# Score operands as pairs of fp16 values in three attention layers

### Which function is being tuned?

```python
q = l2norm(q) * q_scale          # L0, L3; in L2: q = q * 64 ** -0.5
k = l2norm(k) * k_scale          # L0, L3 only; one key head for 16 query heads
sim = einsum('bhid,bjd->bhij', q, k) * 8.0      # L2: without the 8.0
sim = sim + attn_bias            # a table of relative positions in L0, L3; a full input in L2
sim = where(causal, neg, sim)
sim = where(mask, sim, neg)      # a mask over the keys
attn = softmax(sim)
out = einsum('bhij,bjd->bhid', attn, v)
out = ln(out @ Wout, g_out)
```

### Which lines change?

Queries and keys are split into fp16 halves. Each is scaled by a power of two before the split (256 and 1 in L0 and L3, 1/8 and 8 in L2), and the product of the scales is taken out where the bias is added; the table of L0 and L3 is scaled alike. The mask no longer rides on one row: the 64 rows under the high half of the queries hold the constant 2^15 and the 64 rows under the low half of the keys hold the mask times 2^15, so the second product has 128 rows. Turned queries stand in PSUM and in DRAM as fp16. Sixteen heads then fit two PSUM banks, and each bank is emptied by one copy where there were two. In L2 all eight pairs of heads have a place of their own on the chip in place of four.

```diff
-    k_f32 = q2[:, :, :].bitcast(F32).rearrange("p a (t n) -> p a t n", n=P)
+    Q_SCALE, K_SCALE = (COSINE_Q, COSINE_K) if cosine else (PLAIN_Q, PLAIN_K)
...
-    tr_ps = ps("tr_ps", [P, H // 4, ONE_BANK])
+    tr_ps = ps("tr_ps", [P, 2, ONE_BANK])
+    tr16 = tr_ps[:, :, :].bitcast(F16)
...
-            pool.memset(q2[DH:DH + 1, :, :].bitcast(F32), 1.0).then_inc(ones_made, 1)
+            pool.memset(q2[DH:P, :, :], MASK).then_inc(ones_made, 1)
...
-                v.tensor_copy(k_halves[:, 1, :, DH:DH + 1], maskf[:, :].unsqueeze(2))
+                v.tensor_copy(k_halves[:, 1, :, DH:P], spread(maskf[:, :], P - DH))
...
-                v.tensor_tensor(QR[:, t % 2, :, DH:P], qn[:, t % 2, :, :], QRf[:, t % 2, :, 0:DH], ALU.subtract).then_inc(q_lo, 1)
+                v.scalar_tensor_tensor(out=QR[:, t % 2, :, DH:P], in0=qn[:, t % 2, :, :], scalar=Q_SCALE,
+                                       in1=QR[:, t % 2, :, 0:DH], op0=ALU.mult, op1=ALU.subtract).then_inc(q_lo, 1)
...
-                a.activation(QR[:, t % 2, :, 0:DH], qn[:, t % 2, :, :], ACT.Copy).then_inc(q_hi, 1)
+                a.activation(QR[:, t % 2, :, 0:DH], qn[:, t % 2, :, :], ACT.Copy, scale=Q_SCALE).then_inc(q_hi, 1)
...
-                for n in range(2):
-                    g = 2 * n
-                    a.wait_ge(turned[0], 2 + t * GROUPS // 2 + n + 1)
...
+                a.activation(q1[:, :, at(t, P)], heads[:, 0:2, :], ACT.Copy)
+                a.activation(q2[0:DH, :, at(t, P)], heads[0:DH, 0:2, :], ACT.Copy)
+                a.activation(qTs[t % 2][:, 0:HALF, :], heads, ACT.Copy).then_inc(emptied[0], 1)
...
-                for g in range(GROUPS):
-
-                    pe.wait_ge(emptied[g % 2], 2 + max(0, (t - 1) * GROUPS // 2 + g // 2 + 1))
-                    for n in range(4):
-                        last = pe.transpose(tr_ps[:, g, at(n, P)], QRf[:, t % 2, 4 * g + n, :], ident[:, :])
-                    last.then_inc(turned[g % 2], 1)
+                for g in range(2):
+                    pe.wait_ge(emptied[g], 1 + t)
+                    for n in range(HALF):
+                        last = pe.transpose(tr16[:, g, at(n, P)], QR[:, t % 2, HALF * g + n, :], ident16[:, :])
+                    last.then_inc(turned[g], 1)
...
-    q2 = [first_q[1][0:DH + 1, b, 0:RQ * P] for b in range(2)]
+    q2 = [first_q[1][:, b, 0:RQ * P] for b in range(2)]
+    unscale = 1.0 / (COSINE_Q * COSINE_K) if cosine else -1.0
...
-                                       scale=1.0 if cosine else -1.0, scalar=NS[:, u, r:r + 1], op0=ALU.add,
+                                       scale=unscale, scalar=NS[:, u, r:r + 1], op0=ALU.add,
...
-            "K1": sb("K1", [P, B * S], F32R), "K2": sb("K2", [DH + 1, B * S], F32R),
+            "K1": sb("K1", [P, B * S], F16), "K2": sb("K2", [P, B * S], F16),
...
-        qT_dram = nc.dram_tensor("qT", (H, P, S), F32, kind="Internal").ap()
+        qT_dram = nc.dram_tensor("qT", (H, P, S), F16, kind="Internal").ap()
...
-                first_q = [held.enter_context(nc.sbuf_tensor(f"{L}_first_q{n}", [P, 2, S], F32R)) for n in range(2)]
+                first_q = [held.enter_context(nc.sbuf_tensor(f"{L}_first_q{n}", [P, 2, S], F16)) for n in range(2)]
```

More of the change, by code:

```diff
@@ L54 @@
 P_SCALE = float(2 ** 15)
+MASK = float(2 ** 15)
+COSINE_Q, COSINE_K = float(2 ** 8), 1.0
+PLAIN_Q, PLAIN_K = 0.125, 8.0
 V_SCALE = float(2 ** 14)
@@ L297, in _ @@
             link(last)
+            v.wait_ge(zeroed, 2)
+            v.tensor_copy(keep["ident16"][:, :], ident[:, :])
             v.wait_ge(vec_turned, 1)
@@ L532, in project @@
         null_raw = sb("null_raw", [P, 2, H])
[L533 to L539, removed]
+        xT_k = sb("xT_k", [P, KD, NT * P])
+        QR = xT_k[:, :, :].bitcast(F16).rearrange("p a (h n) -> p a h n", n=P)
+        qTs = [keep["O"][:, n, :].bitcast(F16).rearrange("p (h n) -> p h n", n=P) for n in range(2)]
         q_product, q_taken, sq_ready, ss_ready, nrm_ready, qn_ready, q_hi, q_lo, null_sum, chain = (
@@ L545, in project @@
         xT_k = xT
-        pair_hi, pair_lo = ([keep["O"][:, PAIR_DEPTH * half + n, :].bitcast(F32R) for n in range(PAIR_DEPTH)]
+        pair_hi, pair_lo = ([keep["O"][:, j, :].bitcast(F16)[:, half * S:(half + 1) * S] for j in range(PAIRS)]
                             for half in range(2))
@@ L569, in _ @@
                     for bank in range(2):
-                        sp.wait_ge(emptied[bank], 2 + (t + 1) * GROUPS // 2)
+                        sp.wait_ge(emptied[bank], 1 + (t + 1))
                     sp.dma_start(qT_dram[:, :, at(t, P)].rearrange("h p n -> p h n"), qTs[t % 2]).then_inc(q_stored[t % 2], 16)
@@ L576, in _ @@
                         for bank in range(2):
-                            sp.wait_ge(emptied[bank], 2)
+                            sp.wait_ge(emptied[bank], 1)
                     for ready, at_row, half in ((pair_split, 0, pair_hi), (pair_lo_ready, DH, pair_lo)):
@@ L580, in _ @@
                         for n in range(2):
-                            rows = half[j % PAIR_DEPTH][n * DH:(n + 1) * DH, :].bitcast(F32)
+                            rows = half[j][n * DH:(n + 1) * DH, :]
                             if j > 0:
-                                sp.dma_start(qT_dram[2 * j + n, at_row:at_row + DH, :], rows).then_inc(q_stored[j % PAIR_DEPTH], 16)
+                                sp.dma_start(qT_dram[2 * j + n, at_row:at_row + DH, :], rows).then_inc(q_stored[0], 16)
                                 continue
-                            sp.dma_start(q1[at_row:at_row + DH, n, :].bitcast(F32), rows).then_inc(first_in, 16)
+                            sp.dma_start(q1[at_row:at_row + DH, n, :], rows).then_inc(first_in, 16)
                             if half is pair_hi:
-                                sp.dma_start(q2[0:DH, n, :].bitcast(F32), rows).then_inc(first_in, 16)
+                                sp.dma_start(q2[0:DH, n, :], rows).then_inc(first_in, 16)
                     load_second(sp, j)
@@ L594, in _ @@
             for bank in range(2):
-                pool.wait_ge(emptied[bank], 2)
-            pool.memset(q2[DH:DH + 1, :, :].bitcast(F32), 1.0).then_inc(ones_made, 1)
+                pool.wait_ge(emptied[bank], 1)
+            pool.memset(q2[DH:P, :, :], MASK).then_inc(ones_made, 1)
         @block.vector
@@ L654, in keys @@
                 v.tensor_tensor(k_raw[:, :, :], k_raw[:, :, :], repeat(kf[:, :], NT), ALU.mult).then_inc(k_ready, 1)
-                v.tensor_copy(k_halves[:, 1, :, DH:DH + 1], maskf[:, :].unsqueeze(2))
+                v.tensor_copy(k_halves[:, 1, :, DH:P], spread(maskf[:, :], P - DH))
                 v.wait_ge(k_hi, 1)
-                v.tensor_tensor(k_halves[:, 1, :, 0:DH], k_raw[:, :, :], k_f32[:, 0, :, 0:DH], ALU.subtract).then_inc(k_lo, 1)
+                v.scalar_tensor_tensor(out=k_halves[:, 1, :, 0:DH], in0=k_raw[:, :, :], scalar=K_SCALE,
+                                       in1=k_halves[:, 0, :, 0:DH], op0=ALU.mult, op1=ALU.subtract).then_inc(k_lo, 1)
             def place_keys():
-                for bank in range(2):
-                    v.wait_ge(turned[bank], 2)
-                    v.tensor_copy(K2[:, bank * ONE_BANK:(bank + 1) * ONE_BANK], tr_ps[0:DH + 1, bank, :]).then_inc(emptied[bank], 1)
+                v.wait_ge(turned[1], 1)
+                v.tensor_copy(K2[:, :], tr16[:, 1, :]).then_inc(emptied[1], 1)
             def largest_value():
@@ L705, in low_halves, with empty @@
                 v.wait_ge(q_hi, t + 1)
-                v.tensor_tensor(QR[:, t % 2, :, DH:P], qn[:, t % 2, :, :], QRf[:, t % 2, :, 0:DH], ALU.subtract).then_inc(q_lo, 1)
[L708 to L714, removed]
+                v.scalar_tensor_tensor(out=QR[:, t % 2, :, DH:P], in0=qn[:, t % 2, :, :], scalar=Q_SCALE,
+                                       in1=QR[:, t % 2, :, 0:DH], op0=ALU.mult, op1=ALU.subtract).then_inc(q_lo, 1)
+            def empty(t):
+                v.wait_ge(turned[1], 1 + t + 1)
+                wait(v, q_stored[t % 2], t // 2 * 16)
+                v.tensor_copy(qTs[t % 2][:, HALF:H, :], tr16[:, 1, :].rearrange("p (a n) -> p a n", n=P)).then_inc(emptied[1], 1)
             def null_scores(t):
@@ L788, in _ @@
             a.wait_ge(k_ready, 1)
-            a.activation(k_halves[:, 0, :, 0:DH], k_raw[:, :, :], ACT.Copy)
-            a.activation(k_halves[:, 0, :, DH:P], k_raw[:, :, :], ACT.Copy).then_inc(k_hi, 1)
+            a.activation(k_halves[:, 0, :, 0:DH], k_raw[:, :, :], ACT.Copy, scale=K_SCALE)
+            a.activation(k_halves[:, 0, :, DH:P], k_raw[:, :, :], ACT.Copy, scale=K_SCALE).then_inc(k_hi, 1)
             def place_keys():
-                for bank in range(2):
-                    a.wait_ge(turned[bank], 1)
-                    a.activation(K1[:, bank * ONE_BANK:(bank + 1) * ONE_BANK], tr_ps[:, bank, :], ACT.Copy).then_inc(emptied[bank], 1)
+                a.wait_ge(turned[0], 1)
+                a.activation(K1[:, :], tr16[:, 0, :], ACT.Copy).then_inc(emptied[0], 1)
```

(34 more changed lines are left out.)

30 lines of the change are left out of this document (11 added, 19 removed).

### What does the profiler show before the change?

How to read it: one execution, slowest core, us unless ns; L and a number is a source line. 1 busy time by engine, 2 the same in 40 slices (tenths; PEclk the granted TensorE clock), 3 DMA queues, 4 the chain that set the end, 5 groups by cost and what they waited for, 6 DMA issues and landing times. The chain is left out here.

```text
span 988.5 us, 21793 instructions; the slowest of 8 cores (973.8 to 988.5 us)
## 1 busy us (share of the span) xinstructions
PE 858.0 (87%) x8034; PEld 712.8 (72%) x8034; DVE 730.7 (74%) x1572; ACT 602.0 (61%) x1280; POOL 283.0 (29%) x568
## 2 busy tenths in 40 slices
PE   2875987999999988789988989999999987857995
PEld 2453556878888878578865488898888876636885
DVE  4344896989999986666693368888999968565894
ACT  2334576999999983331103258888999841436982
POOL 3500000333333330138000014345554425001551
PEclk9988997999999999899997868888999999877997
DMA  4002254566645400100005959877888420226650
GB/s 119 1 0 51 63 177 129 145 146 161 162 108 109 108 2 1 54 1 1 1 0 142 296 164 279 234 210 223 242 254 243 113 52 1 43 85 157 165 141 12
DMA packets 75818, 113.53 MB, mean 115 GB/s; under 512 B 11140, under 2 KB 53024, under 8 KB 75712
## 3 DMA queue, kind: packets, MB, share of 16 engines
q1 hardware_dynamic: 74672, 111.08, 42.0%
q10 hardware_dynamic: 1040, 1.05, 0.4%
HBM read 92.28 MB, written 18.26 MB: 112 GB/s over the span
## 5 line engine op out<-in xcount | busy, mean ns | idle before, releaser
L1133 PE MATMUL L2a_t_ps<-ident,L2a_prob 128*128 128x128 f32 x576 | 115.8, 301 | 2.7 <-ACT L2a_prob L1231 0.6
L1189 DVE CUSTOM_DVE_ANT_0 L2a_prob<-L2a_s_ps,L_bias,NS 128x512 f32<-128x512 f32 (+7 forms) x128 | 103.3, 807 | 19.2 <-PE L2a_s_ps L1121 13.8
L1133 PE MATMUL L0a_t_ps<-ident,L0a_prob 128*128 128x128 f32 x576 | 109.5, 287 | 3.5 <-ACT L0a_prob L1231 0.9
L1189 DVE CUSTOM_DVE_ANT_0 L0a_prob<-L0a_s_ps,L_bias,NS 128x512 f32<-128x512 f32 (+7 forms) x128 | 101.8, 805 | 9.0 <-PE L0a_s_ps L1121 9.0
L1198 DVE SCALAR_TENSOR_TENSOR L0a_pT_lo<-L0a_t_ps,L0a_pT_hi 128x512 f16<-128x512 f32 x144 | 97.4, 689 | 12.5 <-ACT L0a_pT_hi L1240 12.2
L1198 DVE SCALAR_TENSOR_TENSOR L2a_pT_lo<-L2a_t_ps,L2a_pT_hi 128x512 f16<-128x512 f32 x144 | 96.9, 688 | 10.9 <-ACT L2a_pT_hi L1240 10.2
L1231 ACT ACTIVATE L2a_prob<-L2a_prob,L2a_ext 128x512 f32<-128x512 f32 (+7 forms) x128 | 98.6, 772 | 8.9 <-DVE L2a_ext L1189 8.9
L1231 ACT ACTIVATE L0a_prob<-L0a_prob,L0a_ext 128x512 f32<-128x512 f32 (+7 forms) x128 | 98.6, 772 | 6.4 <-DVE L0a_ext L1189 6.1
L1240 ACT ACTIVATE L2a_pT_hi<-L2a_t_ps 128x512 f16<-128x512 f32 x144 | 84.0, 591 | 19.4 <-PE L2a_t_ps L1133 17.4
L1240 ACT ACTIVATE L0a_pT_hi<-L0a_t_ps 128x512 f16<-128x512 f32 x144 | 83.2, 589 | 14.0 <-PE L0a_t_ps L1133 12.1
L1119 PE MATMUL L2a_s_ps<-K,L_first_q 128*128 128x512 f32 x192 | 81.2, 423 | 3.5 <-PEq L100 2.5
(11 more groups left out here) (464 smaller groups left out, 2539.1 us busy)
## 6 DMA issues: line engine op xcount, KB each, us to landing
L_bias<-table SPq DMA_DIRECT2D x32, 512.0 KB, 6.6
L_first_q<-qT SPq DMA_DIRECT2D x28, 512.0 KB, 4.5
qT<-O SPq DMA_DIRECT2D x10, 1024.0 KB, 5.5
L_bias<-in_fside_16xSxS SPq DMA_DIRECT2D x16, 512.0 KB, 7.9
L_first_q<-qT SPq DMA_DIRECT2D x28, 256.0 KB, 5.4
L_bias<-in_fside_16xSxS SPq DMA_DIRECT2D x16, 448.0 KB, 6.7
qT<-O SPq DMA_DIRECT2D x28, 256.0 KB, 5.9
L_bias<-in_fside_16xSxS SPq DMA_DIRECT2D x16, 384.0 KB, 9.4
```

The lines of the kernel that those rows point to most:

```text
L1133: last = pe.transpose(t_ps[bank][:, j * P:(j + 1) * P], prob[u % 2][:, s * P:(s + 1) * P], ident[:, :])
L1189: v.tensor_tensor_reduce(out=prob[par][:, at:at + n], in0=s_ps[p % 2][:, 0:n], in1=src, scale=1.0 if cosine else -1.0, scalar=NS[:, u, r:r ...
```

### How fast was the old version?

| what | value |
|---|---|
| time, median of 3 runs | 997.09 us (995.1 to 1000.64) |
| the profiled execution's own time | 990.24 us |
| its span on the slowest core | 988.5 us |
| spans of the 8 cores | 973.8 to 988.5 us |
| TensorE busy (products) | 858.0 us, 87% of the span |
| VectorE busy | 730.7 us, 74% |
| ScalarE busy | 602.0 us, 61% |
| the three attention loops, start to end | 158 to 365, 574 to 790, 886 to 963 us |

### What happened to the run time?

Run time went down by 4.1%.

The changed kernel took 954.91 us (median of 4 runs, 951.57 to 965.42) against 996.38 us, a ratio of 0.9594 with a 95% interval of 0.9511 to 0.9677: faster by 41 us, where 20 had been forecast and 962 was the low end of the range. The profiled execution took 965.42 us. Medians hold every execution, while ratios leave out those in which one half of the chip was held at a lower clock.

A forecast was written before the change was run, and what follows sets the result against it. TensorE was taken as the first limit of the long attention stages, VectorE and ScalarE close under it. Savings of 7, 7 and 2 us there and 4 us in the projections took 997 to 977 us, 8 times in 10 between 962 and 992.

The forecast's parts named there:

- the 997 us from which the forecast started: Whole kernel: the starting time from which the forecast took 20 us of gain to reach 977 us.
- the projections at 4 us in all: Projections ahead of the attention stages: fewer transpose passes, one copy per bank and half the query bytes save 4 us.
- Half the query bytes: Projections: halved query bytes, listed among the reasons for the 4 us, without a size of their own.
- its long passes: Projections: VectorE, busy 48 of 58 us, keeps its long passes, which holds the gain to 4 us.
- one copy for two: Projections: one copy per bank in place of two, part of the 4 us.
- TensorE's saving: Attention stages: 26 us from first score products plus some 6 us from narrow 128-column chunks, 32 us together.
- the long first product: Attention rows: first score product, after short fp16 products, takes 0.32 us; 0.09 us is unhidden fp32 query load; 288 rows.
- Half of the saving: Attention stages: of TensorE's 32 us half shows as time, 7, 7 and 2 us.
- 20 to 28 us under TensorE: Two long attention stages: TensorE is the first limit, VectorE and ScalarE lie some 20 to 28 us under it.
- the exponentials and splits that the forecast named: Attention stages: these stand close behind TensorE, so only half of its 32 us is counted.
- The 64 constant rows: Second score product: 128 rows in place of 65 are free in time, the columns being the same.
- The rival: First attention's clock falls from 0.98 to 0.89, up to 21 us more, about 1,014 us; slower by over 0.5%: 0.07.

### Why was the prediction wrong?

The direction was right, and the measured 954.9 us lay 22 us under the 977 that were forecast and outside the range of 962 to 992. Two things make up the 22 us. Compared on cores of equal clock, and in a second comparison of 988.2 with 961.6 us (ratio 0.9716, interval 0.9676 to 0.9755), the gain is 28 to 30 us, where 20 were forecast: 8 to 10 us are an error of the sum. The other 12 us of the first comparison (996.4 to 954.9 us) did not come back. The old kernel took 988.2 to 989.9 us whenever it ran again, the changed one 961.6, and why the first comparison lay wider is not known; no step of the forecast bears on it. Taken off the 997 us from which the forecast started, 28 to 30 us would have ended at 967 to 969, inside the range. The main cause of the gain is not the score products but the projections: at equal clock they gave 17 us (8.9 us in L2, 3.9 us in L0, 4.2 us in L3), the three attention loops 12 us (5.0, 5.3 and 1.4 us). The two errors had opposite signs, so the sum came nearer to the gain than its steps did.

*The step that failed: the projections at 4 us in all.* They gave 17. The forecast argued its 4 us from transposes, copies and VectorE's share in L0's projection, and passed over the projection of L2, where the turned queries come straight from the product and the engines' work is unchanged. What ended that stage was the queue that issues the transfers: a pair of heads took it 4 stores of 0.77 to 1.04 us and a bias load, 3.9 to 4.9 us, while the engines made a pair in 3.43 us. It fell behind, and TensorE stood idle 10.1 us before the loop. With rows of half the bytes a store takes 0.59 us, a pair 3.0 us, and the idle time is 1.9 us. With the wide stores put back alone (and the four places that go with them) the stage took 52.4 us against 45.6, and the other projections and the long loops stayed within 0.2 us: so the stores are 6.8 of its 9 us. "Half the query bytes" stood in the forecast, but as one word among the projections, with no price of its own.

*The rest of the 4 us: the turning, mis-sized.* With the old fp32 turning put back alone, L0's projection took 74.4 us against 70.1, L3's 37.9 against 34.2 and L2's, where the keys are turned, 47.3 against 45.6: 9.7 us in all. VectorE did not keep its long passes: its busy time fell by 5.6 us in L0's stretch (56.1 to 50.5), and there are chains, such as the last tile's turning (4.4 to 2.6 us in L3's), with no other work beside them. The copy out of PSUM paid more than "one copy for two": 1,024 fp16 elements took VectorE 684 ns, as long as 512 in fp32 (683 ns). The Trainium skill, page "VectorE: DVE Perf Modes", section "Why PSUM operands drop a tier", says that any PSUM operand caps an operation at twice the basic rate, and at the basic rate for fp32; this trace agrees, with those two numbers.

*The loops: saving right, share too high.* TensorE's saving was foreseen well: the first product of a row went from 0.32 to 0.22 us and its weight load from 190 to 98 ns, and busy time fell by 11.0 and 12.3 us in the two long loops and 3.9 in the third, 27 us where 32 were forecast. That the long first product comes from the short fp16 products ahead of it does not hold: in the old kernel's first loop 61 of 76 such products with 512 columns follow fp32 transposes instead and cost as much (0.31 us, against 0.32 behind fp16 products). Half of the saving was to show as time, 16 us over three loops; about 12 did. With the score products alone put back to fp32r (the first head's queries serving every head) the two long loops took 5.2 and 5.8 us more, as much as they had lost. The forecast set VectorE and ScalarE 20 to 28 us under TensorE; that was their distance to the length of the stretches. To TensorE's busy time it was 14 to 24 us there, and 14 to 16 us in both long loops on a core at a clock of 0.94 (204.9 and 205.4 us busy against 189 to 191). And the first to hold TensorE up were not the exponentials and splits that the forecast named but VectorE's row extremes: TensorE waited 5.9 us for them in the first loop where it had waited 1.0, and 1.6 us for exponentials where it had been 0.9. With the second score product left out altogether TensorE lost another 28.5 us of busy time and that loop only 1.8 us, the rest being waits for exponentials (20.7 us), row extremes (11.6) and the split (6.0). So once TensorE has 194 us of work in a loop of 206, VectorE and ScalarE with 190 us each, and the handing over between the engines, set its length.

*What held.* The 64 constant rows cost nothing: the second product took 0.21 us with 128 rows after 0.23 with 65. The rival, a clock drawn down by a denser fp16 stream, did not come: the long loops of the changed kernel show 0.98 and 0.99, and the kernel with fp32r scores and all else as changed had no higher clock (0.927 to 0.940 by core, 0.915 to 0.941 in the changed one).

*What stays open.* In the old kernel some cores took 221 to 228 us for L2's loop and the start of the stage behind it, at a granted clock of 0.89 in one of them, where others took 218; in the profiled executions of the changed kernel none took over 215. Putting fp32r scores back alone did not bring it back (219 to 220 us on all cores). What lowered that clock was not found, and whether any of the first comparison's extra 12 us comes from it is not known.

### What carries over to other kernels?

Price the queue that issues transfers as an engine: count its instructions in a stage, multiply by the issue length in the trace, and compare with the pace of the arithmetic; where issues of one kind vary in length (bias loads of one size: 0.58 to 1.06 us) and fewer bytes beside them make them short and even (0.58 to 0.60 us), their length is a sign of loaded transfer engines, and bytes are what to cut. When three engines are busy 190 to 205 of 211 us, a saving on the first of them shows only until the next ones hold it up, whatever its own size: here 5 us of 11, then 2 of 28, and the loop stayed at 204 us with no engine busy over 190. What holds TensorE up is read from the waits of its products, which account for its idle time (5.6 of the 6.0 us that it gained), not from those of its weight loads (8.8 us), which run ahead of them. On a chip whose cores are granted different clocks, compare stage lengths on cores of equal clock before the end-to-end times: two comparisons of the same two kernels gave 41 and 28 us, while the projections and long loops of the changed kernel, on a core at 0.937 and over the cores of another execution at a mean of 0.940, agreed within half a microsecond.

### What was not expected of the hardware?

VectorE copied 1,024 fp16 elements a partition out of PSUM in 684 ns and 512 fp32 elements in 683 ns, while ScalarE took 1,008 to 1,025 ns for 1,024 elements from fp16 and 1,017 to 1,032 ns from fp32, so only VectorE gained by the type. A store of 64 rows of 2 KB occupied the issuing queue 0.59 us, one of 64 rows of 4 KB 0.77 to 1.04 us, and a bias load of unchanged size 0.58 to 0.60 us beside the first and 0.58 to 1.06 us beside the second, with the transfer engines 76% and 92% busy: in these traces an issue is longer under load. And taking 28.5 us of work from the busiest engine of a loop of 206 us moved its end by 1.8 us.
